# Router gates from tanh with one comparison and one weighting, and the layer norm's shift on GpSimd

## The diff under test

The two gates of the best two experts are now `(1 + tanh(-gap/2)) / 2` and `(1 + tanh(gap/2)) / 2`, with gap the second logit less the first: two ScalarE activations in place of one exponential, and no addition, reciprocal and product on VectorE. The half moves into the factor of the hidden product (0.25 for routed chunks). The one-hot rows are compared in one instruction on the integer indices, and weighted in one. The shift of the norm, minus mean times deviation, is formed on GpSimd by two multiplications around the power, in place of one VectorE instruction.

```diff
-        iota8 = sb("iota8", [P, SUB, EXPERTS])
+        iota8 = sb("iota8", [P, EXPERTS])
...
             def deviation(done, normed, m, neg, v, r, shift, t):
...
+                pool.tensor_tensor(out=neg[:, :], in0=m[:, :, 0], in1=minus_one[:, :], op=ALU.mult)
                 pool.tensor_tensor(out=r[:, :], in0=v[:, :], in1=minus_half[:, :], op=ALU.pow).then_inc(done, 1)
+                pool.wait_ge(done, t * 5 + 4)
+                pool.tensor_tensor(out=shift[:, :], in0=neg[:, :], in1=r[:, :], op=ALU.mult).then_inc(done, 1)
...
             def gap(S, t):
                 act.wait_ge(S.gap, t + 1)
-                act.activation(gv[:, 1, :], gv[:, 0, :], ACT.Exp).then_inc(S.egap, 1)
+                act.activation(th[:, :, 0], gv[:, :], ACT.Tanh, scale=-0.5)
+                act.activation(th[:, :, 1], gv[:, :], ACT.Tanh, scale=0.5).then_inc(S.egap, 1)
...
             def moments(done, src, b, m, v, t):
+                if counted(t):
+                    count = dve.compute_val(t * 5)
+                    dve.wait_ge(consts_ready, 1)
+                    dve.wait_ge(done, count)
...
-            def shift(done, normed, m, r, s, t):
-
-                dve.wait_ge(done, t * 5 + 4)
-                if counted(t):
-                    dve.wait_ge(normed, t)
-                dve.scalar_tensor_tensor(out=s[:, :], in0=m[:, :, 0], scalar=-1.0, in1=r[:, :],
-                                         op0=ALU.mult, op1=ALU.mult).then_inc(done, 1)
...
             def top_two(S, t):
...
-                dve.tensor_copy(ixf[:, :, :], ix8[:, :, 0:2]).then_inc(S.top, 1)
+                dve.tensor_tensor(hot[:, :, :, :], iota8[:, :].unsqueeze(1).unsqueeze(1).to_broadcast([P, SUB, 2, EXPERTS]),
+                                  ix8[:, :, 0:2].unsqueeze(3).to_broadcast([P, SUB, 2, EXPERTS]),
+                                  ALU.is_equal).then_inc(S.top, 1)
+
+            def gates(S, t):
+
+                dve.wait_ge(S.egap, t + 1)
                 dve.wait_ge(S.top, t * TOP + 4)
-                for k in range(2):
-                    ins = dve.tensor_tensor(hot[:, k], iota8[:, :, :],
-                                            ixf[:, :, k:k + 1].to_broadcast([P, SUB, EXPERTS]), ALU.is_equal)
-                ins.then_inc(S.top, 1)
-
-            def gates(S, t):
-
-                dve.wait_ge(S.egap, t + 1)
-                dve.tensor_scalar(gv[:, 2, :], gv[:, 1, :], 1.0, None, ALU.add).then_inc(S.top, 1)
-                dve.wait_ge(S.top, t * TOP + 6)
-                dve.reciprocal(gv[:, 3, :], gv[:, 2, :]).then_inc(S.top, 1)
-                dve.wait_ge(S.top, t * TOP + 7)
-                dve.tensor_tensor(gv[:, 4, :], gv[:, 1, :], gv[:, 3, :], ALU.mult).then_inc(S.top, 1)
-                dve.wait_ge(S.top, t * TOP + 8)
-                for k in range(2):
-                    ins = dve.tensor_tensor(hot[:, k], hot[:, k],
-                                            gv[:, 3 + k, :].unsqueeze(2).to_broadcast([P, SUB, EXPERTS]), ALU.mult)
-                ins.then_inc(S.top, 1)
-                dve.wait_ge(S.top, t * TOP + 9)
+                flat = hot[:, :, :, :].rearrange("p j k e -> p (j k) e")
+                dve.scalar_tensor_tensor(out=flat, in0=th[:, :, :].rearrange("p j k -> p (j k)").unsqueeze(2)
+                                         .to_broadcast([P, 2 * SUB, EXPERTS]), scalar=1.0, in1=flat,
+                                         op0=ALU.add, op1=ALU.mult).then_inc(S.top, 1)
+                dve.wait_ge(S.top, t * TOP + 5)
                 if counted(t):
                     dve.wait_ge(S.gates_T, t)
...
-                dve.scalar_tensor_tensor(out=dst, in0=ub[:, o, :], scalar=0.5, in1=psB[o],
+
+                dve.scalar_tensor_tensor(out=dst, in0=ub[:, o, :], scalar=0.25 if c < ROUTED else 0.5, in1=psB[o],
                                          op0=ALU.mult, op1=ALU.mult).then_inc(S.h, 1)
```

More of the change, by code:

```diff
@@ L68 @@
 BEFORE = ATT_TILES - RING
-TOP = 9
+TOP = 5
 def counted(count):
@@ L171, in macaron @@
         var, var2 = sb("var", [P, SUB]), sb("var2", [P, SUB])
-        minus_half = sb("minus_half", [P, SUB])
+        minus_half, minus_one = sb("minus_half", [P, SUB]), sb("minus_one", [P, SUB])
+        mneg, mneg2 = sb("mneg", [P, SUB]), sb("mneg2", [P, SUB])
         rstd2, nmr2 = sb("rstd2", [P, SUB]), sb("nmr2", [P, SUB])
@@ L178, in macaron @@
         ix8 = sb("ix8", [P, SUB, EXPERTS], U32)
-        ixf = sb("ixf", [P, SUB, 2])
-        hot = sb("hot", [P, 2, SUB, EXPERTS])
-        gv = sb("gv", [P, 5, SUB])
+        hot = sb("hot", [P, SUB, 2, EXPERTS])
+        gv = sb("gv", [P, SUB])
+        th = sb("th", [P, SUB, 2])
         gate = sb("gate", [P, EXPERTS, SUB])
@@ L517, in _ @@
             pool.memset(minus_half[:, :], -0.5)
+            pool.memset(minus_one[:, :], -1.0)
             pool.memset(head_of[:, :], 1.0)
-            pool.iota(ix8[:, :, :].bitcast(I32), pattern=[[0, SUB], [1, EXPERTS]], base=0, channel_multiplier=0)
+            pool.iota(ix8[:, 0, :].bitcast(I32), pattern=[[1, EXPERTS]], base=0, channel_multiplier=0)
             link(pool.memset(pick[:, 0:32], 1.0))
@@ L526, in _ @@
                                pattern=[[-DH, 32]], channel_multiplier=1)
-            pool.tensor_copy(iota8[:, :, :], ix8[:, :, :].bitcast(I32))
+            pool.tensor_copy(iota8[:, :], ix8[:, 0, :].bitcast(I32))
             link(pool.affine_select(out=three, in_=three, compare_op=ALU.is_ge, fill=0.0, base=0,
@@ L563, in projection_weights_low, with deviation @@
                                    op=ALU.subtract).then_inc(wp_low, 1)
-            def deviation(done, normed, v, r, t):
+            def deviation(done, normed, m, neg, v, r, shift, t):
                 count = pool.compute_val(t * 5 + 3)
@@ L571, in deviation @@
                     pool.wait_ge(normed, t)
+                pool.tensor_tensor(out=neg[:, :], in0=m[:, :, 0], in1=minus_one[:, :], op=ALU.mult)
                 pool.tensor_tensor(out=r[:, :], in0=v[:, :], in1=minus_half[:, :], op=ALU.pow).then_inc(done, 1)
+                pool.wait_ge(done, t * 5 + 4)
+                pool.tensor_tensor(out=shift[:, :], in0=neg[:, :], in1=r[:, :], op=ALU.mult).then_inc(done, 1)
             def front_dev(S, t):
-                deviation(S.stats, S.xn, var, rstd, t)
+                deviation(S.stats, S.xn, mv, mneg, var, rstd, nmr, t)
             def back_dev(t):
-                deviation(stats2, xn2_ready, var2, rstd2, t)
+                deviation(stats2, xn2_ready, mv2, mneg2, var2, rstd2, nmr2, t)
             pool.sem_inc(exp_done, RING)
@@ L928, in moments @@
                 dve.tensor_scalar(v[:, :], m[:, :, 1], EPS, None, ALU.add).then_inc(done, 1)
-            def shift(done, normed, m, r, s, t):
-                dve.wait_ge(done, t * 5 + 4)
-                if counted(t):
-                    dve.wait_ge(normed, t)
-                dve.scalar_tensor_tensor(out=s[:, :], in0=m[:, :, 0], scalar=-1.0, in1=r[:, :],
-                                         op0=ALU.mult, op1=ALU.mult).then_inc(done, 1)
             def front_moments(S, t):
                 moments(S.stats, tok_sub, bn, mv, var, t)
-            def front_shift(S, t):
-                shift(S.stats, S.xn, mv, rstd, nmr, t)
             def top_two(S, t):
@@ L955, in top_two @@
                 dve.wait_ge(S.top, t * TOP + 2)
-                dve.tensor_tensor(gv[:, 0, :], mx8[:, :, 1], mx8[:, :, 0], ALU.subtract).then_inc(S.gap, 1)
+                dve.tensor_tensor(gv[:, :], mx8[:, :, 1], mx8[:, :, 0], ALU.subtract).then_inc(S.gap, 1)
                 for j in range(SUB):
@@ L960, in top_two @@
                 dve.wait_ge(S.top, t * TOP + 3)
-                dve.tensor_copy(ixf[:, :, :], ix8[:, :, 0:2]).then_inc(S.top, 1)
-                dve.wait_ge(S.top, t * TOP + 4)
-                for k in range(2):
-                    ins = dve.tensor_tensor(hot[:, k], iota8[:, :, :],
-                                            ixf[:, :, k:k + 1].to_broadcast([P, SUB, EXPERTS]), ALU.is_equal)
-                ins.then_inc(S.top, 1)
+                dve.tensor_tensor(hot[:, :, :, :], iota8[:, :].unsqueeze(1).unsqueeze(1).to_broadcast([P, SUB, 2, EXPERTS]),
+                                  ix8[:, :, 0:2].unsqueeze(3).to_broadcast([P, SUB, 2, EXPERTS]),
+                                  ALU.is_equal).then_inc(S.top, 1)
@@ L977, in gates @@
-                for k in range(2):
-                    ins = dve.tensor_tensor(hot[:, k], hot[:, k],
-                                            gv[:, 3 + k, :].unsqueeze(2).to_broadcast([P, SUB, EXPERTS]), ALU.mult)
-                ins.then_inc(S.top, 1)
-                dve.wait_ge(S.top, t * TOP + 9)
+                dve.wait_ge(S.top, t * TOP + 4)
+                flat = hot[:, :, :, :].rearrange("p j k e -> p (j k) e")
+                dve.scalar_tensor_tensor(out=flat, in0=th[:, :, :].rearrange("p j k -> p (j k)").unsqueeze(2)
+                                         .to_broadcast([P, 2 * SUB, EXPERTS]), scalar=1.0, in1=flat,
```

(18 more changed lines are left out.)

## The computation

```python
def _layernorm(x, axis=-1, eps=1e-05):
    m = jnp.mean(x, axis=axis, keepdims=True)
    v = jnp.var(x, axis=axis, keepdims=True)
    return (x - m) / jnp.sqrt(v + eps)
...
logits = xf @ router_w + router_b
topk_vals, topk_idx = jax.lax.top_k(logits, BEST_K)            # best 2 of 8
sparse = jnp.full_like(logits, -jnp.inf)
sparse = sparse.at[jnp.arange(T)[:, None], topk_idx].set(topk_vals)
gates = jax.nn.softmax(sparse, axis=-1)
routed = jax.vmap(_expert, in_axes=(None, 0, 0, 0))(xf, routed_w1, routed_w3, routed_w2)
routed_out = jnp.einsum('etd,te->td', routed, gates)
shared_out = jax.vmap(_expert, in_axes=(None, 0, 0, 0))(xf, shared_w1, shared_w3, shared_w2).sum(axis=0)
...
x = x + 0.5 * _L0_ffn_ref(_layernorm(x, axis=-1), ...)
x = x + _L0_attn_ref(_layernorm(x, axis=-1), ...)
x = x + 0.5 * _L0_ffn_ref(_layernorm(x, axis=-1), ...)
```

## The kernel as it stood

| | |
|---|---|
| time, median of three runs | 687.15 us |
| the profiled execution's own span | 686.7 us |
| TensorE busy | 597.1 us (87%) |
| VectorE busy | 490.1 us (71%) |
| ScalarE busy | 413.9 us (60%) |
| GpSimd busy | 311.1 us (45%) |
| VectorE, gate plus one (L971), x16 | 8.1 us, 505 ns each |
| VectorE, reciprocal of the gate (L973), x16 | 2.8 us, 178 ns each |
| VectorE, weighting (L978), x32 | 6.9 us, 256 ns each |
| VectorE, sum of the two weighted (L984), x16 | 4.4 us, 277 ns each |

### Profiler output for the unedited kernel

The page is one execution under the profiler, slowest core; times in us unless marked ns, Lnnn a source line. Parts: engine busy times, 40 slices in busy tenths (PEclk is TensorE's granted clock), DMA queues, the critical chain, the costliest instruction groups (busy, mean ns, idle before and its releaser), DMA issues. The chain is left out here.

```text
span 686.7 us, 13513 instructions
## 1 busy us (share of the span) xinstructions
PE 597.1 (87%) x3890; PEld 390.9 (57%) x3890; DVE 490.1 (71%) x998; ACT 413.9 (60%) x602; POOL 311.1 (45%) x466
## 2 busy tenths in 40 slices
PE   3688879778865999999999999999999787888887
PEld 2476668657744545444444454444445466766676
DVE  7889998888867066555566665555666699988884
ACT  3274443444142988888888888888888532333331
POOL 5345675477362343434344434343444444444452
PEclk9789999999996999999999999999999999999999
DMA  8522353444369123333232234332322234343333
GB/s 226 154 63 64 124 184 93 154 145 130 112 198 324 31 68 96 99 100 94 66 99 70 71 95 99 99 95 66 99 76 48 63 93 114 95 110 100 79 78 93
DMA packets 44979, 73.26 MB, mean 107 GB/s; under 512 B 8464, under 2 KB 19088, under 8 KB 44944
## 3 DMA queue, kind: packets, MB, share of 16 engines
q1 hardware_dynamic: 43216, 69.70, 36.8%
q10 hardware_dynamic: 1728, 3.15, 1.5%
HBM read 47.40 MB, written 25.43 MB: 106 GB/s over the span
## 5 line engine op out<-in xcount | busy, mean ns | idle before, releaser
L875 ACT ACTIVATE pr<-ps 128x1024 f32<-128x1024 f32 x288 | 275.6, 1027 | 40.9 <-PE ps L1500 32.7
L1482 PE MATMUL ps<-qz,kst 128*128 128x512 f32 (+2 forms) x768 | 181.9, 370 | 2.4 <-issue 2.4
L1482 PEld LDWEIGHTS ps<-qz,kst 128*128 128x128 f32 x768 | 120.9, 191 | 104.2 <-ACT pr L875 86.7
L699 POOL TENSOR_SCALAR_AFFINE_SELECT pr<-pr 128x256 f32<-128x256 f32 x224 | 103.3, 461 | 142.4 <-ACT pr L875 142.4
L1500 PE MATMUL ps<-pr,vv 128*32 128x512 f32 (+3 forms) x1536 | 153.2, 495 | 0.0
L773 ACT ACTIVATE tu<-ps 128x512 f32<-128x512 f32 x80 | 47.5, 593 | 99.5 <-PE ps L1312 97.8
L1229 DVE RECIPROCAL half<-half 128x1024 f32<-128x1024 f32 x15 | 98.3, 6552 | 0.5
L593 POOL TENSOR_TENSOR pr<-pr 128x512 f32<-128x512 f32 x64 | 81.8, 1287 | 37.0 <-DMA pr<-g_d 16.8
L1359 PE MATMUL ps<-w,pr 128*128 128x128 f32 x640 | 85.8, 283 | 9.3 <-POOL pr L593 9.2
L1359 PEld LDWEIGHTS ps<-w,pr 128*128 128x128 f32 x640 | 82.8, 199 | 16.0 <-POOL pr L593 8.5
L1222 DVE COPY half<-ps 128x512 f32<-128x512 f32 x16 | 11.0, 690 | 79.2 <-PE ps L1500 79.2
(11 more groups left out here) (135 smaller groups left out, 768.6 us busy)
## 6 DMA issues: line engine op xcount, KB each, us to landing
pr<-g_d SPq DMA_DIRECT2D x32, 512.0 KB, 6.5
v_d<-vst SPq DMA_DIRECT2D x32, 256.0 KB, 2.4
vv<-v_d SPq DMA_DIRECT2D x16, 512.0 KB, 3.4
qst<-qh_d SPq DMA_DIRECT2D x32, 128.0 KB, 2.6
kst<-kh_d SPq DMA_DIRECT2D x32, 128.0 KB, 3.1
m_d<-mrow SPq DMA_DIRECT2D x4, 512.0 KB, 6.4
qh_d<-rh SPq DMA_DIRECT2D x8, 256.0 KB, 2.0
ql_d<-rl SPq DMA_DIRECT2D x8, 256.0 KB, 2.3
```

What stands on the lines that cost most here:

```text
L699: pool.affine_select(out=blocks, in_=blocks, compare_op=ALU.is_ge, fill=0.0, base=0, pattern=[[0, 2], [1, P]], channel_multiplier=-1).then ...
L875: act.activation(pr[:, k % PROBS, :], psS[k % RING], ACT.Exp, scale=SCALE).then_inc(exp_done, 1)
L1482: ins = pe.matmul(psS[k % RING][:, c:c + n], kst[:, p, kb * P:(kb + 1) * P], qz[:, p, g, q:q + n], start=True, stop=True)
```

## A guess before measuring

VectorE was taken to set the pace of both feed-forward phases. Of 57 us saved there, 21 + 12 = 33 us reach the end, less 2 us for added ScalarE and GpSimd work: 656 us, range 643 to 671.

## Measured

New time over old: 0.9661, so faster.

The changed kernel took 664.93 us (median of four runs, 661.77 to 667.41) against 686.9 us for the kernel before (four runs, 686.11 to 687.42) on the same chip: a ratio of 0.9661, interval 0.9619 to 0.9703. It is 22 us faster by the medians, 3.2%, and 3.4% by the ratio.

The account below looks back on a forecast made before the run.

Parts of the forecast that it names:

- What VectorE saves: Both feed-forward phases: removed VectorE instructions and the waits between them save about 60 us, taken as 57 us.
- The shift counted as a saving: Norms of the feed-forward phases: the 24 shifts leave VectorE, 18.5 us of its work.
- a fixed share of VectorE's saving reaches the end: Both feed-forward phases: 33 us, some 58% of what VectorE saves, comes off the kernel's time.
- The ceiling set beside the share: Both feed-forward phases: the gain cannot exceed TensorE's idle time, some 50 to 60 us.
- Seven inner steps of 3 us in the first phase: First feed-forward phase: 3 us come off each of seven inner steps, 21 us.
- The last phase: Last feed-forward phase: 1.7 us come off each of seven inner steps, 12 us.
- The way to a slower kernel: Norms and gated products: GpSimd's two extra operations cost 1.06 us each, its chain sets the pace, near 692 us; slower 0.05.

## Afterwards

### Why the prediction held its range but not its sum

The forecast was 656 us with a range of 643 to 671, faster with 0.92. The kernel took 664.9 us, inside the range: 22 us came off where 31 were counted.

**The main cause of the gain.** VectorE hands the routing gate over sooner in the inner steps of the first feed-forward phase: 5.3 us from the router's logits to the finished gate instead of 7.0. Over four steps TensorE's wait for that gate fell from 12.7 to 3.7 us, and with it its idle time from 19.1 to 9.9 us. Its busy time fell by another 5.4 us, as the granted clock stood at 1.00 instead of 0.93 (matmuls of 0.39 us where they took 0.63 after the long wait). That is 14.6 of the 15.5 us that the first phase lost. The prediction had named this path: small router operations on VectorE that hold up TensorE, with a wait of 2.81 us for the gate as its example. The clock it did not count. In the first phase the gain comes from the router's instructions (the single comparison without a cast, the gates from tanh and the single weighting): with the norm's shift put back on VectorE the kernel took 664.3 us, with only the shift moved 691.1 us, slower than before.

**What VectorE saves: mis-sized.** The prediction took 57 us off VectorE. It was 34.8. Removed instructions had been expensive because they waited for GpSimd, and the wait moved to those that stayed: the sum of the two weighted rows, untouched in size, rose from 4.4 to 14.2 us, the weighting from 6.9 to 13.5. The prediction said that part of the price may move and then hardly charged it. That it is a wait for GpSimd is shown by the run in which GpSimd's products were cut to 16 columns: those instructions fell from medians of 1182 and 1002 ns to 217 and 226. The Trainium skill, in "SBUF — State Buffer", section "Who interferes with whom", states that a VectorE instruction with two SBUF inputs contends with a GpSimd instruction that reads SBUF. The traces agree: the first product of hidden values, which has one input in PSUM, stays between 626 and 690 ns over all 80 in the changed kernel, while the subtraction, comparison, weighting and sum with both inputs in SBUF range from about 0.2 to 1.3 us. Two inputs in SBUF are not the only case that waits. In the kernel before, the addition of one took 155 to 1230 ns and the cast 171 to 892 ns, each with one input in SBUF, while the reciprocal, also with one, stayed at 177 to 180.

**The shift counted as a saving: wrong.** 18.5 us of VectorE's work was booked as gain, at the common rate. Moved alone it made the kernel 0.6% slower: GpSimd's instructions then stood without a gap beside the router's section, and logits to gate grew from 7.0 to 8.3 us. On top of the router part it brings nothing that can be measured (664.3 against 663.7 and 664.9 us): in the profiled runs it takes 3 to 4 us off the first phase, and the last phase takes 147.7 us without it, 150.5 and 145.3 with it. That closing GpSimd's gaps is why it costs time is read from the timelines; no run tested it by itself.

**That a fixed share of VectorE's saving reaches the end: wrong as a rule.** 22 of 34.8 us is 63%, close to the 58% taken, but by chance. With tanh gates and the shift moved, but the old cast and two comparisons, VectorE was 19.5 us less busy and the kernel took 687.2 us, no faster. With the single comparison alone it was 11.2 us less busy and 1.2% faster, none of it in the first phase. Both halves of the router part together bring 22 us. (The tanh gates without the moved shift were not run.) The ceiling set beside the share, 50 to 60 us of TensorE's idle time, does not fit the trace either: TensorE was idle 59.3 us in the first phase and 30.3 in the last. Of the 22.3 us between the two profiled runs 17 came off this idle time and 5 off its busy time, through the clock. The first phase's steps went with the length of the section up to the gate and with TensorE's clock: at 6.6 us and more they took 23 to 26 us at 0.85 to 0.93, at 5.3 us and less 18 to 22 us at 0.92 to 1.00. Why the step changes so steeply between 5.3 and 6.6 us is not settled. The clock is part of it: it accounts for a third of the changed kernel's gain in these steps, and with the single comparison alone it fell to 0.86 and took back more (4.2 us of busy time in four steps) than the shorter wait for the gate gave (1.4 us).

**Seven inner steps of 3 us in the first phase: four.** An inner step is the time from one tile to the next. Four of them gained 3.6 us each; the intervals before them hardly changed (20.79 and 20.22 us to 21.53 and 19.59), and there the section to the gate had taken 4.0 us already.

**The last phase: near in size, the reason not borne out.** The prediction counted 1.7 us for each of seven inner steps, 12 us. Five inner steps went from 18.0 to about 16.3 us, and 11.4 us came off up to the residual of tile 5, the instruction that adds the mixture's output to the tokens. From there to the end it took 32.3 us instead of 27.7, 4.6 us back. In a second profile of the same kernel it took 29.0 us, 1.3 back, and the phase as a whole was 12.0 us shorter. In both profiles GpSimd waited 9.4 us for the last tile's gates to come through memory (7.09 before) and TensorE behind it 2.9 us (1.33), because the shorter steps no longer cover the trip. After this wait TensorE's matmuls of 512 columns took 0.63 us in the first profile and 0.39 in the second, which makes 2.9 of the 3.3 us between the two ends. With the last tile's gates sent off earlier TensorE did not wait there, and the kernel took 660.6 us instead of 663.7. But the 6.5 to 6.9 us of this phase also came off with the shift moved alone and with the single comparison alone, so the gain here does not keep step with what VectorE is spared.

**The way to a slower kernel: not what happened.** GpSimd's two additional instructions per norm were feared at 1.06 us each, like the power. They took 0.24 and 0.20 us.

### What to carry to other kernels

When small VectorE instructions last several times their shortest duration, look at GpSimd's timeline beside them before counting what their removal saves. If each ends just behind a GpSimd instruction, as here, the price is one GpSimd instruction per VectorE instruction, and it can move to the next one: count the instructions left in the section, not the busy time removed. Moving work to GpSimd to relieve VectorE can lengthen the very section it should relieve. Where steps get shorter, check what they used to hide, such as the last tile's memory trip. And compare the granted clock of two profiles before a difference between them is put down to a wait.

### What the runs showed of the hardware that was not expected

- Two VectorE comparisons of 128x32 took 2.44 us beside an unbroken row of GpSimd instructions of 1.27 us, and 0.29 us together where GpSimd stood still at the end of the kernel before (at 662.23 us). VectorE got one such instruction through per GpSimd instruction.
- After a wait of 2.81 us and one of 1.01 close behind it, the next six matmuls of 512 columns took 0.79 and then 0.63 us (the lower clock of 1.2 GHz), and later ones 0.39 again; after waits of 0.93 and 1.01 us in the changed kernel they stayed at 0.39 (2.4 GHz). In the kernel with the router part alone, waits of 0.87 and 1.01 us were followed by the lower one. In two profiles of the changed kernel the same wait at the end, 2.93 and 2.94 us, was followed by 0.63 us matmuls in one and by 0.39 in the other. The length of the waits just before does not decide it by itself.
